# An eight-core graph network: the self part and the hop product as TensorE steps of their own, with new sequences

### Which function is being tuned?

```python
h = jnp.maximum(_layernorm(x), 0.0)            # ahead of each layer
# layer 0
deg = jnp.sum(adj, axis=-1, keepdims=True)
agg = jnp.einsum('bij,bjf->bif', adj, h) / jnp.maximum(deg, EPS)
x = x + relu(jnp.concatenate([h, agg], axis=2) @ W.T)
# layer 1: q, k, v; w = softmax over nodes of sum(scores * adj); x = x + w * v
# layer 2: three graph convolutions adj @ (x @ W) + b, relu after the first two
# layer 3
e = leaky_relu(sj[:, None, :] + si[:, :, None] + ab[0])
transition = adj * exp(e) / (row sum + 1e-12)
H, Xk = 0, h
for k in range(3):
    H = H + Xk @ Wk[k] + bk[k]
    Xk = jnp.einsum('bij,bjd->bid', transition, Xk)
x = x + relu(H)
```

### What was edited?

The self part of `sage0` and `sage1` becomes the steps `self0` and `self1`, and the hop products of `diff_z`, `diffuse0` and `diffuse1` become `hop_z`, `hop_a` and `hop_b`. Each takes the bank; the second part, under the old name, adds to it and signals. All four sequences and the assignment of the banks are new, and so is FILL: 5, 5 and 12 dummies become 9, 2 and 8, the last eight now ahead of `self0` of pair 0. The sequences are cut here.

```diff
--- before.py
+++ after.py
-FILL = {("turn_first", 1): 5, ("sage_y", 0): 5, ("turn0", 1): 12}
+FILL = {("turn_first", 1): 9, ("sage_y", 0): 2, ("self0", 0): 8}
...
 TENSOR = """
-    turn_first/0.0 turn_first/1.1 sage_y/0.2 turn0/1.3 sage0/0.4 sage1/0.5 turn0/2.6 sage_y/1.7 sage_y/2.0 sage1/1.1
-    turn0/3.2 sage0/1.3 sage1/2.4 sage0/2.5 turn1/0.6 sage_y/3.7 turn0/4.0 qkv1/0.1 qkv0/0.2 sage1/3.3 turn0/5.4
...
-    diff_z/5.4 diff_y1/7.5 diff_y0/7.6 diffuse0/5.7 att_rows/7.0 diffuse1/5.1 trans/6.2 diff_z/6.3 trans/7.4
-    diff_z/7.5 diffuse1/6.6 diffuse0/6.7 diffuse0/7.0 diffuse1/7.1
+    turn_first/0.1 turn_first/1.1 sage_y/0.0 self0/0.6 self1/0.4 turn0/1.7 sage0/0 sage1/0 self0/1.7 turn0/2.4
+    sage_y/1.3 self1/1.2 sage_y/2.1 self1/2.0 turn0/3.5 sage1/1 self0/2.6 sage0/1 turn1/0.4 sage0/2 sage1/2 sage_y/3.2
...
+    diffuse1/4 turn3/7.2 hop_z/5.1 diff_z/5 diff_y0/7.6 diff_y1/7.5 hop_a/5.2 att_rows/7.0 trans/6.3 hop_b/5.7
+    diffuse0/5 hop_z/6.1 diffuse1/5 diff_z/6 trans/7.6 hop_z/7.3 hop_b/6.6 diff_z/7 diffuse1/6 hop_a/6.7 diffuse0/6
+    hop_a/7.0 diffuse0/7 hop_b/7.2 diffuse1/7
 """.split()
...
 VECTOR = """
-    first_stats/0 degree/0 first_stats/1 degree_inv/0 first_scale/0 first_scale/1 turn_first/0 split_first/0
-    split_first/1 degree/1 turn_first/1 stats0/1 moments0/1 degree_inv/1 split/1 stats0/2 moments0/2 degree/2 sage_y/0
...
+    first_stats/0 degree/0 degree_inv/0 first_scale/0 first_stats/1 turn_first/0 first_scale/1 split_first/0
+    split_first/1 turn_first/1 stats0/1 moments0/1 degree/1 degree_inv/1 split/1 stats0/2 moments0/2 degree/2
...
 BANK_OF = {(step, int(rest.split(".")[0])): int(rest.split(".")[1])
-           for step, rest in (entry.split("/") for entry in TENSOR)}
+           for step, rest in (entry.split("/") for entry in TENSOR) if "." in rest}
+FREED_BY = {"self0": "sage0", "self1": "sage1", "hop_z": "diff_z", "hop_a": "diffuse0", "hop_b": "diffuse1"}
 
 
 def parsed(order):
...
 
 
 
-        tensor_order = list(BANK_OF)
+        tensor_order = parsed(entry.split(".")[0] for entry in TENSOR)
         last_user, user_before = {}, {}
-        for entry in tensor_order:
+        for entry in BANK_OF:
             user_before[entry] = last_user.get(BANK_OF[entry])
             last_user[BANK_OF[entry]] = entry
-        products = sorted({step for step, _ in tensor_order})
+        products = sorted({step for step, _ in tensor_order} - set(FREED_BY))
         mm = {step: sem(f"{step}_mm") for step in products}
         read = {step: sem(f"{step}_read") for step in products if step != "logit_row"}
         hi = {s: sem(f"{s}_hi") for s in
...
         w_halves = [w_agg, w_self, w_qkv, w_gcn[0], w_gcn[1], w_gcn[2], part(w_hop[2], 0, feat), w_hop[1], w_hop[0]]
         w_stage = [t.rearrange("p (c o) -> p c o", c=fc) for t in stage]
 
-        W_NEEDED = {"sage0": 1, "sage1": 1, "qkv0": 2, "qkv1": 2, "hid1": 3, "hid2": 4, "supp3": 5,
-                    "diff_y0": 6, "diff_y1": 6, "diff_z": 7, "diffuse0": 8, "diffuse1": 8}
+        W_NEEDED = {"self0": 1, "self1": 1, "qkv0": 2, "qkv1": 2, "hid1": 3, "hid2": 4, "supp3": 5,
+                    "diff_y0": 6, "diff_y1": 6, "hop_z": 7, "hop_a": 8, "hop_b": 8}
         STAGE_FREE = {"z2": 3, "hid": 5, "z3": 7, "floored": 8}
         SMALL_LOADS = 2
 
...
                 act.wait_ge(mm["att_w"], 1)
                 nc.scalar.activation(w_att[0], view("att_w", 0, fc, 2), ACT.Copy).then_inc(att_hi, 1)
 
-            def take_hi(step, buffer, halves, users, func, *dims):
+            def take_hi(step, buffer, halves, users, func, *dims, held=None):
 
                 def do(j):
                     act.wait_ge(mm[step], j + 1)
                     wait_slot(act, buffer, j, *(mm[user] for user in users))
-                    nc.scalar.activation(halves[j][0][:], view(step, j, *dims), func).then_inc(hi[step], 1)
+                    nc.scalar.activation(halves[j][0][:], view(held or step, j, *dims), func).then_inc(hi[step], 1)
                 return do
 
             def turn_first(g):
...
                 def do(j):
                     act.wait_ge(mm[step], j + 1)
                     wait_slot(act, "sage_relu", j, got["x1"])
-                    nc.scalar.activation(sage_relu[j][:, g, :], view(step, j, feat), ACT.Relu,
+                    nc.scalar.activation(sage_relu[j][:, g, :], view(f"self{g}", j, feat), ACT.Relu,
                                          scale=deg_inv[j][:, g:g + 1]).then_inc(read[step], 1)
                 return do
 
...
                 "att_rows": att_rows, "exponent": exponent, "transition": transition,
                 "trans": take_hi("trans", "transT", transT, ["diffuse0", "diffuse1"], ACT.Copy, 2, P),
 
-                "diff_z": take_hi("diff_z", "diff", diff, [], ACT.Copy, 2, feat),
+                "diff_z": take_hi("diff_z", "diff", diff, [], ACT.Copy, 2, feat, held="hop_z"),
             })
 
         @block.vector
...
                 dve.wait_ge(got["deg_floor"], j + 1)
                 nc.vector.reciprocal(deg_inv[j][:], deg_floor[j][:]).then_inc(got["deg_inv"], 1)
 
-            def take_lo(step, halves, *dims):
+            def take_lo(step, halves, *dims, held=None):
 
                 def do(j):
                     h, l = halves[j]
                     dve.wait_ge(hi[step], j + 1)
-                    nc.vector.tensor_tensor(l[:], view(step, j, *dims), h[:].bitcast(F32),
+                    nc.vector.tensor_tensor(l[:], view(held or step, j, *dims), h[:].bitcast(F32),
                                             ALU.subtract).then_inc(read[step], 1)
                 return do
 
...
                     if j < DEPTH["floored"]:
                         dve.wait_ge(w_lo, STAGE_FREE["floored"])
                         dve.wait_ge(mm["att_w"], 1)
-                    nc.vector.tensor_tensor(floored[j][:, g, :], view(step, j, feat), minus_bias_diff[:],
+                    nc.vector.tensor_tensor(floored[j][:, g, :], view("hop_a" if g == 0 else "hop_b", j, feat), minus_bias_diff[:],
                                             ALU.max).then_inc(read[step], 1)
                 return do
 
...
                 "diff_y0": diff_y("diff_y0", 0), "diff_y1": diff_y("diff_y1", 1),
                 "att_col0": attention_columns("diff_y0", 0), "att_col1": attention_columns("diff_y1", 1),
                 "alpha": alpha_rows, "row_inv": row_inverse,
-                "trans": take_lo("trans", transT, 2, P), "diff_z": take_lo("diff_z", diff, 2, feat),
+                "trans": take_lo("trans", transT, 2, P), "diff_z": take_lo("diff_z", diff, 2, feat, held="hop_z"),
                 "diffuse0": diffuse("diffuse0", 0), "diffuse1": diffuse("diffuse1", 1),
                 "y0": finish_last("y0", 0), "y1": finish_last("y1", 1),
             })
...
                 before = user_before[step, j]
                 if before:
                     user, q = before
+                    user = FREED_BY.get(user, user)
                     pe.wait_ge(got["prob"] if user == "logit_row" else read[user], q if user == "turn0" else q + 1)
 
             def weight_split(step, j):
...
                             pick(support[j], g)).then_inc(mm[step], 1)
                 return do
 
-            def project_and_spread(step, graphs_of_step, w, moved_ready):
+            def hop_product(step, graphs_of_step, w):
 
                 def do(j):
                     free_bank(step, j)
...
                     v = view(step, j, len(graphs_of_step), feat)
                     for i, g in enumerate(graphs_of_step):
                         for c in range(fc):
-
                             product(v[:, i, :], pick(hT[3][j], g, c), pick(w, c), start=i == 0 and c == 0, stop=False)
+                return do
+
+            def hop_spread(step, product_step, graphs_of_step, moved_ready):
+
+                def do(j):
                     for r in moved_ready:
                         pe.wait_ge(r, j + 1)
+                    v = view(product_step, j, len(graphs_of_step), feat)
                     for i, g in enumerate(graphs_of_step):
                         last = product(v[:, i, :], pick(transT[j], g), pick(diff[j], g), start=False, stop=True)
                     last.then_inc(mm[step], 1)
                 return do
 
-            def sage(step, g):
+            def sage_self(step, g):
 
                 def do(j):
                     free_bank(step, j)
...
                     v = view(step, j, feat)
                     for c in range(fc):
                         product(v, pick(hT[0][j], g, c), pick(w_self, c), start=c == 0, stop=False)
+                return do
+
+            def sage(step, g):
+
+                def do(j):
                     pe.wait_ge(got["adjT_split"], j + 1)
                     pe.wait_ge(read["sage_y"], j + 1)
-                    product(v, pick(adjT_split[j], g), pick(sage_y[j], g), start=False).then_inc(mm[step], 1)
```

(93 more changed lines are left out.)

32 lines of the change are left out of this document (6 added, 26 removed).

### Where does the old version spend its time?

How to read it: one execution, slowest core, us unless ns; L and a number is a source line. 1 busy time by engine, 2 the same in 40 slices (tenths; PEclk the granted TensorE clock), 3 DMA queues, 4 the chain that set the end, 5 groups by cost and what they waited for, 6 DMA issues and landing times.

```text
span 184.1 us, 4286 instructions; the slowest of 8 cores (183.0 to 184.1 us)
## 1 busy us (share of the span) xinstructions
PE 175.5 (95%) x1412; PEld 173.3 (94%) x1412; DVE 142.0 (77%) x474; ACT 119.2 (65%) x284; POOL 89.8 (49%) x165
## 2 busy tenths in 40 slices
PE   6678999999999999999999999999999999999993
...
DVE  2595699899999979897979899758636677748463
...
PEclk9997999999999999999999999999999999999998
DMA  6999993000000000000000000000100000014013
...
DMA packets 5493, 9.98 MB, mean 54 GB/s; under 512 B 736, under 2 KB 2272, under 8 KB 5472
## 3 DMA queue, kind: packets, MB, share of 16 engines
...
## 4 chain that ended last, share of the span: by engine, by line
PE 91%; DVE 3%; DMA 3%; POOL 1%; ACT 1%; issue 0%; SPq 0%; POOLq 0%; DVEq 0%
PE bank L924 24%; PE bank L926 24%; PE bank L925 24%; PE bank L1064 8%; PE bank L938 6%; DMA given<-in_packed_dram 3%; PE bank L1076 2%; PE bank L1120 1%; PE bank L1098 1%; ACT z_s L515 1%; PE bank L1089 1%; PE bank L1083 0%; PE bank L1109 0%; DVE hT_lo_s L704 0%; POOL rstd L380 0%
## 5 line engine op out<-in xcount | busy, mean ns | idle before, releaser
L374 POOL TENSOR_SCALAR var_eps<-mean_var 128x2 f32<-128x2 f32 x31 | 9.2, 296 | 59.5 <-DVE mean_var L679 58.5
L924 PE MATMUL bank<-w_hop_lo,hT_hi_s 128*128 128x256 f32 (+1 forms) x96 | 28.3, 295 | 0.0
L926 PE MATMUL bank<-w_hop_hi,hT_hi_s 128*128 128x256 f32 (+1 forms) x96 | 27.0, 281 | 0.0
L925 PE MATMUL bank<-w_hop_hi,hT_lo_s 128*128 128x256 f32 (+1 forms) x96 | 27.0, 281 | 0.0
L380 POOL TENSOR_TENSOR rstd<-var_eps,minus_half 128x2 f32<-128x2 f32 x31 | 22.8, 734 | 0.7
L671 DVE BATCH_NORM_STATS2 stats<-given 128x6 f32<-128x256 f32 x62 | 22.8, 410 | 0.1
L515 ACT ACTIVATE z_s<-given,shift,rstd 128x256 f32<-128x256 f32 x32 | 17.4, 594 | 6.4 <-POOL shift L394 6.4
L925 PEld LDWEIGHTS bank<-w_hop_hi,hT_lo_s 128*128 128x128 f32 x96 | 18.2, 190 | 0.0
L924 PEld LDWEIGHTS bank<-w_hop_lo,hT_hi_s 128*128 128x128 f32 x96 | 18.2, 189 | 0.0
L926 PEld LDWEIGHTS bank<-w_hop_hi,hT_hi_s 128*128 128x128 f32 x96 | 18.1, 189 | 0.0
L938 PE MATMUL bank<-ident,z_s 128*128 128x128 f32 x92 | 14.3, 279 | 1.9 <-ACT z_s L515 1.9
...
## 6 DMA issues: line engine op xcount, KB each, us to landing
...
z_s<-in_packed_dram SPq DMA_DIRECT2D x4, 256.0 KB, 12.0
...
```

What stands on the lines that cost most here:

```text
L924: nc.tensor.matmul(out_ap, lh, rl, start=start, stop=False, skip_group_check=True)
L925: nc.tensor.matmul(out_ap, ll, rh, start=False, stop=False, skip_group_check=True)
L926: return nc.tensor.matmul(out_ap, lh, rh, start=False, stop=stop, skip_group_check=True)
```

### How fast was the old version?

| measure | value |
|---|---|
| time, median of 3 runs (lowest to highest) | 185.69 us (185.61 to 185.76) |
| span of the profiled execution, slowest core | 184.1 us |
| spans of the 8 cores | 183.0 to 184.1 us |
| mean granted TensorE clock, median of each die | 0.995 and 0.989 |

### What happened to the run time?

Run time went down by 1.3%.

| | before | after |
|---|---|---|
| time, median of 4 runs | 185.72 us | 183.58 us (182.32 to 184.25) |
| ratio, 95% interval | | 0.9874 (0.9831 to 0.9917) |
| span of the profiled execution, slowest core | 184.1 us | 182.5 us |
| its cores | 183.0 to 184.1 us | 179.9 to 182.5 us |

A forecast was written before the change was run, and what follows sets the result against it. The prediction took TensorE to bound the kernel, with slack only at the start. Its terms, -1.4 (matmuls), -0.7 (clock) and +0.6 (new wait), sum to -1.5 us, giving 184.2 us, range 183.1 to 185.9 us.

The forecast's parts named there:

- TensorE bounds the kernel, and only the start has slack: Whole kernel: TensorE busy 20.00 of 20 us between 40 and 60 us, idle about 1.9 us only at the start.
- Twelve self matmuls of pair 0 leave the path, 1.4 us: Start: twelve matmuls, 0.12 us apart, run inside the wait for z_s of pair 1, saving 1.4 us.
- About 1 us of idle time stays ahead of the transposes of pair 1: Start: the moved matmuls end at 13.4 us, z_s is ready at 14.45 us, leaving about 1 us idle.
- The clock, 0.7 of 1.4 us: Start, slow stretch: some fifteen matmuls 0.21 us apart put 1.4 us at stake; half counted, 0.7 us saved.
- A new wait of 0.6 us for hT_lo of pair 1: Start, after the transposes and six aggregation matmuls: TensorE waits for hT_lo of pair 1, 0.6 us lost.
- The other side, new waits in the saturated middle that eat the lead: Middle: many waits of some tenths eat the lead and 0.8 us more, 186.5 us; chance of slower 0.15.
- The tail and the hop steps add nothing: Tail: looks the same, with diff_z of pair 7 still covered by 18 matmuls, 2.1 us.

### Why the prediction came out right in the total, and where its terms were off

The main cause of the 2.14 us is a lead of TensorE at the start of the kernel. By 25 us it has done 13.2 us of useful work instead of 11.3, because the self matmuls of pair 0 (12 of them, 12 x 0.12 = 1.4 us) stand where TensorE waited 1.93 us for the input z_s of pair 1, and self matmuls of pair 1 stand where those of pair 0 were, so that no wait for pair 2 opens there. With these two pairs put back in the changed kernel it took 186.00 us instead of 183.58, and the work done by 25 us fell to 11.4 us. The second half of the cause is that the rest of the new sequences keeps the lead: with the new start and the old rest, 13.6 us of work was done by 25 us, and the kernel still took 185.11 us, since TensorE then waited 1.3 us between 25 and 31 us. In the profiled executions the mean core span went from 183.4 to 180.8 us, 2.6 us: 1.9 us of that is work done earlier by 25 us, and about half a microsecond comes behind it.

- **TensorE bounds the kernel, and only the start has slack.** Right. On core 0 both kernels have 642 matmuls from 100 to 175 us, in 75.00 us of busy time.
- **Twelve self matmuls of pair 0 leave the path, 1.4 us.** This term was mis-sized and is the step that missed. All three terms of the forecast, -1.4 for the matmuls, -0.7 for the clock and +0.6 for a new wait, are about pair 0, -1.5 us together. Putting pair 0 back in the changed kernel cost 0.8 us (184.38 against 183.58 us, and 181.4 against 180.6 us in the mean core span), the clock included. The traces show why it is less: with pair 0 put back, one distance between matmuls, ahead of the transposes of pair 1, is 2.2 us too long; in the changed kernel three are, for w_self_lo, sage_y_lo and hT_lo, about 1.4 us together on most cores. In the old sequences moving pair 0 alone left the time where it was (185.30 us, ratio 0.999, interval 0.996 to 1.002): there the wait of 1.93 us for pair 1 became 0.75 us for pair 1 and 1.16 us for pair 2. A matmul that moves into a wait saves its time only if TensorE doesn't wait again for the next input.
- **About 1 us of idle time stays ahead of the transposes of pair 1.** Wrong in the changed kernel. On core 0 the self matmuls begin at 11.47 us and z_s is used at 13.13 us without a wait. In the profiled executions z_s of pair 1 is begun at 12.8 us on average over the cores, against 13.2 us. The cores of one execution differ by more than that, but the order of the start goes with it: in the six profiled kernels that begin in the new order the mean is 12.5 to 12.8 us, in the four that begin in the old one 13.1 to 13.5 us. VectorE's new order, without the row sums ahead of the statistics of pair 1, is a likely reason, and no run isolates it.
- **The clock, 0.7 of 1.4 us.** About right for the slowest core, which counts, and too large for the mean. The granted clock was down in 46 of 96 core spans of the kernel before and in 2 of 32 after. In the kernel before such a core took 183.35 us and the others 182.51, so 0.84 us for a core that it hits, whatever else sets these cores apart, and the mean core gains about 0.3 to 0.4 us. On the slowest core of the kernel before, 1.93 us of idle time comes ahead of the fall; TensorE's clock then reads 0.50, the level of 1.2 GHz, between 15.7 and 19.0 us. The Trainium skill, TensorE: Matmul & The Clock Gate, Part 1 (The HAM clock gate), says that this gate follows how busy TensorE has been recently and halves the clock when it was not. The profile of the changed kernel agrees with that: the one core with a fall recorded in the first 25 us, core 4, had waited 2.06 us just before it, and the waits of the others at that place were 0.45 us or less. But a wait of that length doesn't decide it. In the profiled execution of the kernel before, the clock of cores 0 and 6 stayed at 1.00 behind waits of 1.93 and 1.92 us, and with all self steps put back, where every core waits about 2 us at that place and again later, only 4 of 32 core spans were hit. What made the falls rarer is thus not shown.
- **A new wait of 0.6 us for hT_lo of pair 1.** Nearly right: the distance ahead of that step is 0.51 us too long on most cores. Two more were not foreseen: about 0.55 us for w_self_lo and about 0.4 us for sage_y_lo.
- **What the sum left out.** The self part of pair 1, ahead of the transposes of pair 2, is worth 1.6 us in time (186.00 against 184.38 us when it too is put back) and 1.1 us in the mean core span, no less than pair 0. The prediction read the diff only up to the first wait. Its total, -1.5 us against -2.1 us, came near partly by luck: an overrated pair 0 and an omitted pair 1 partly cancel.
- **The other side, new waits in the saturated middle that eat the lead.** It didn't occur: between 40 and 60 us TensorE is busy 20.00 of 20 us, with 158 matmuls (156 before), on the slowest core, and with 157 in both kernels on core 0. It was a real danger, though, as the old rest behind the new start shows.
- **The tail and the hop steps add nothing.** Right for the gain, by the equal counts from 100 to 175 us. But the new sequences depend on the split: with the hop products put back the kernel took 188.47 us, and core 0 had 604 matmuls in that stretch instead of 642.

Three things stay open. Behind 25 us the changed kernel needs about half a microsecond less than the work left should take by the distances of before; there are two changes fewer from transposes to products (42 against 44 counted from the timelines), each 0.08 us, and some scattered waits fewer, and no run separates them. How much of the lead is due to the split and how much to the new order of the other engines wasn't separated: the new order without the early self matmuls of pairs 0 and 1 gave 186.00 us, no gain, and the early self matmuls of pair 0, with or without half of those of pair 1, gave none in the old order (185.30 and 185.88 us). And the dummies went from 22 to 19 and to other places; no run changes them alone.

The Trainium skill, Trainium Kernel Development and Optimization, section Performance Expectations, warns that matmul busy time is a bad metric for how close a kernel is to its limit, because matmuls are pipelined. The traces agree as far as small waits go: on core 0 of the changed kernel the self matmuls of pair 1 start 0.39 us behind the matmul before them instead of 0.12, which is 0.27 us lost, but that matmul's 0.28 us cover most of it and 0.11 us count as idle. So the leads here were read from numbers of matmuls and distances between starts.
